# Sorted positions for the first layer's query tiles, and a separate load for the residual, in a two-layer attention kernel

## The diff under test

A second copy of x, `x_tiles`, comes from the host with its positions sorted so that positions t, t + 8, t + 16, ... stand together. `x_raw` is loaded from it, so theta, phi and g have sorted positions, and a query tile is 128 adjacent columns. `x_keep` needs x in its old order: it is loaded by its own DMA from `x` and then scaled in place by ACT. The waits follow: the load of `x_raw` waits for the split and no more for `x_keep`; the load of `x_keep` waits for the last reader of the image before. The scaling moves from step 0 to step 1, and in a trip from step k + 5 to k + 8.

```diff
-KEEP_X = {0: 0, 5: 1, **{LOOP_FROM + PERIOD * (i - 2) + 5: i for i in range(2, B)}}
+FETCH_X = {0: 0, 2: 1, **{LOOP_FROM + PERIOD * (i - 2) + 4: i for i in range(2, B)}}
+KEEP_X = {1: 0, 5: 1, **{LOOP_FROM + PERIOD * (i - 2) + 8: i for i in range(2, B)}}
 LOAD_X = {0: 1, 6: 2, **{LOOP_FROM + PERIOD * (i - 2) + 7: i + 1 for i in range(2, B - 1)}}
...
-                sp.dma_start(x_raw[:, cols(h)], x[0, :, cols(h)]).then_inc(x_first[h], 16)
+                sp.dma_start(x_raw[:, cols(h)], x_tiles[0, :, cols(h)]).then_inc(x_first[h], 16)
...
                 if k in LOAD_X:
                     b = LOAD_X[k]
-                    sp.wait_ge(x_kept, b + it)
-                    sp.dma_start(x_raw[:, :], x[b + it]).then_inc(x_loaded, 16)
+                    sp.wait_ge(x_split, 2 * b + 2 * it)
+                    sp.dma_start(x_raw[:, :], x_tiles[b + it]).then_inc(x_loaded, 16)
+                if k in FETCH_X:
+                    b = FETCH_X[k]
+                    if b == 1:
+                        sp.wait_ge(x_fetched, 16)
+                    if b >= 2:
+                        sp.wait_ge(misc_drained, groups(("z", b - 1, 1), it))
+                    dst = x_keep_0 if b == 0 else x_keep
+                    sp.dma_start(dst[:, :], x[b + it]).then_inc(x_fetched, 16)
...
-                        queries = slice(TPB * h + t, N, KT)
+                        queries = slice((TPB * h + t) * P, (TPB * h + t + 1) * P)
...
             def keep_x(b, it):
-                act.wait_ge(x_split, 2 * b + 2 + 2 * it)
-                if b >= 2:
-                    act.wait_ge(misc_drained, groups(("z", b - 1, 1), it))
+                act.wait_ge(x_fetched, 16 * (b + 1) + 16 * it)
                 dst = x_keep_0 if b == 0 else x_keep
-                nc.scalar.activation(dst[:, :], x_raw[:, :], ACT.Identity, scale=keep[:, 0:1],
+                nc.scalar.activation(dst[:, :], dst[:, :], ACT.Identity, scale=keep[:, 0:1],
                                      bias=keep[:, 1:2]).then_inc(x_kept, 1)
...
-                    if k == 0:
+                    if k == 1:
                         act.wait_ge(keep_made, 2)
...
+        "x_tiles": np.ascontiguousarray(a(x).reshape(B, C, P, KT).transpose(0, 1, 3, 2).reshape(B, C, N)),
```

More of the change, by code:

```diff
@@ L179, with build @@
 SPLIT_COLS = 5 * P
-def build(nc, x, weights_t, columns, qk_bias, g_bias, gates, out):
+def build(nc, x, x_tiles, weights_t, columns, qk_bias, g_bias, gates, out):
     f32, f32r = mybir.dt.float32, mybir.dt.float32r
@@ L297, in build @@
         x_split = sem("x_split")
+        x_fetched = sem("x_fetched")
         x_kept = sem("x_kept")
```

## What the kernel has to compute

```python
# layer 0 (w = 0.5)
theta = _conv1x1(x, theta_w, theta_b).reshape(B, Ch, N)
phi = _conv1x1(x, phi_w, phi_b).reshape(B, Ch, N)
g = _conv1x1(x, g_w, g_b).reshape(B, Ch, N)
scores = jnp.einsum('bcn,bcm->bnm', theta, phi)
attn = jax.nn.softmax(scores, axis=-1)
y = jnp.einsum('bnm,bcm->bnc', attn, g)
y = y.reshape(B, Ch, H, W)          # (N, Ch) memory read as (Ch, H, W)
z = (1.0 - w) * x + w * _conv1x1(y, wz_w, wz_b)
# layer 1, on z: q and k with 16 channels, v with 128
att = softmax(jnp.einsum('bdi,bdj->bij', q, k) / sqrt(16))
out = gamma * jnp.einsum('bcj,bij->bci', v, att)
fused = conv1x1(concatenate([out, z]), Wf) + bf
```

## Where the time went without the edit

| | |
|---|---|
| median of 3 runs | 558.24 us (557.75 to 558.55) |
| span of the profiled execution | 556.1 us |
| busy: PE, PEld, DVE, ACT, POOL | 96%, 83%, 78%, 67%, 55% of the span |
| matmuls | 2933 |
| moved by DMA | 9.21 MB |

### Its profile

The page is one execution under the profiler, slowest core; times in us unless marked ns, Lnnn a source line. Parts: engine busy times, 40 slices in busy tenths (PEclk is TensorE's granted clock), DMA queues, the critical chain, the costliest instruction groups (busy, mean ns, idle before and its releaser), DMA issues.

```text
span 556.1 us, 9700 instructions
## 1 busy us (share of the span) xinstructions
PE 533.2 (96%) x2933; PEld 463.9 (83%) x2933; DVE 432.3 (78%) x633; ACT 372.2 (67%) x668; POOL 303.1 (55%) x288
## 2 busy tenths in 40 slices
PE   7898999999999999999999999999999999899996
PEld 6878787887889888898888988889788998787886
DVE  5947687688787887878877888778887786989973
ACT  5655567567784667657777486765867647778773
POOL 1565257684276742865448752578516681274442
PEclk9999999999999999999999999999999999999999
DMA  3010000001000010001000010000100000000011
GB/s 115 1 38 2 0 1 0 2 2 58 0 21 0 18 38 0 19 0 57 0 0 19 0 57 0 0 19 0 57 0 0 19 1 19 1 2 18 3 39 38
DMA packets 4630, 9.21 MB, mean 17 GB/s; under 512 B 896, under 2 KB 1408, under 8 KB 4608
## 3 DMA queue, kind: packets, MB, share of 16 engines
q1 hardware_dynamic: 4464, 8.80, 4.7%
q10 hardware_dynamic: 144, 0.13, 0.1%
HBM read 4.74 MB, written 4.19 MB: 16 GB/s over the span
## 4 chain that ended last, share of the span: by engine, by line
PE 80%; DVE 7%; ACT 6%; issue 5%; POOL 1%; DMA 1%; ACTq 0%; DVEq 0%
PE trans L485 17%; PE accum L509 9%; PE accum L511 9%; PE accum L510 9%; PE scores L450 5%; PE scores L475 5%; PE scores L451 4%; PE scores L452 4%; PE misc L450 3%; PE misc L452 3%; PE misc L451 3%; PE misc L536 3%; ACT probs L621 2%; DVE pt_lo L753 2%; ACT pt_hi L630 2%
## 5 line engine op out<-in xcount | busy, mean ns | idle before, releaser
L753 DVE TENSOR_TENSOR pt_lo<-trans,pt_hi 128x512 fp32r<-128x512 f32 x256 | 164.6, 685 | 56.4 <-ACT pt_hi L630 54.9
L630 ACT ACTIVATE pt_hi<-trans 128x512 fp32r<-128x512 f32 x256 | 139.7, 597 | 79.2 <-PE trans L485 77.9
L743 DVE TENSOR_REDUCE neg_max<-scores 128x1 f32<-128x1024 f32 x128 | 155.7, 1216 | 2.2 <-PE scores L452 1.3
L621 ACT ACTIVATE probs<-scores,neg_max 128x1024 f32<-128x1024 f32 x128 | 143.8, 1124 | 4.2 <-DVE neg_max L743 3.8
L485 PE MATMUL trans<-ident,probs 128*128 128x128 f32 x1024 | 135.5, 275 | 10.9 <-DVE pt_lo L753 7.2
L485 PEld LDWEIGHTS trans<-ident,probs 128*128 128x128 f32 x1024 | 115.0, 141 | 26.1 <-DVE pt_lo L753 8.4
L450 PE MATMUL scores<-phi_hi,theta_hi 128*128 128x512 f32 x112 | 57.0, 509 | 0.1
L509 PE MATMUL accum<-pt_hi,g_hi 128*128 128x512 f32 x136 | 54.4, 400 | 0.0
L510 PE MATMUL accum<-pt_lo,g_hi 128*128 128x512 f32 x136 | 53.5, 394 | 0.0
L511 PE MATMUL accum<-pt_hi,g_lo 128*128 128x512 f32 x136 | 53.4, 393 | 0.0
L858 POOL TENSOR_TENSOR theta_hi<-proj_full,zero 128x512 fp32r<-128x512 f32 x14 | 14.5, 1038 | 60.2 <-ACT proj_full L649 60.2
(11 more groups left out here) (161 smaller groups left out, 1067.6 us busy)
## 6 DMA issues: line engine op xcount, KB each, us to landing
out_dram<-o_sb SPq DMA_DIRECT2D x15, 256.0 KB, 2.0
x_raw<-x_dram SPq DMA_DIRECT2D x7, 512.0 KB, 3.6
x_raw<-x_dram SPq DMA_DIRECT2D x2, 256.0 KB, 3.7
w_all<-weights_t_dram SPq DMA_DIRECT2D x1, 336.0 KB, 3.8
out_dram<-o_sb SPq DMA_DIRECT2D x2, 128.0 KB, 1.9
w_all<-weights_t_dram ACTq DMA_DIRECT2D x1, 128.0 KB, 3.8
g_bias_rows<-g_bias_dram SPq DMA_DIRECT2D x1, 64.0 KB, 3.4
col<-columns_dram SPq DMA_DIRECT2D x1, 2.5 KB, 3.1
```

The costliest lines, as they stand in the source:

```text
L621: nc.scalar.activation(probs[:, k % 2, :], scores[:, k % 2, :], ACT.Exp, bias=neg_max[:, k % 4:k % 4 + 1], accum_out=row_sum[:, slot(gb), ...
L630: nc.scalar.activation(pt_hi[:, gb % 2, 4 * bank:4 * bank + 4, t * P:(t + 1) * P], trans[:, cols(bank)].rearrange("p (n q) -> p n q", n=4) ...
L743: nc.vector.tensor_reduce(neg_max[:, k % 4:k % 4 + 1], scores[:, k % 2, :], AX.X, ALU.max, negate=True).then_inc(max_ready, 1)
L753: nc.vector.tensor_tensor(pt_lo[at], trans[:, cols(bank)].rearrange("p (n q) -> p n q", n=4), f(pt_hi[at]), ALU.subtract).then_inc(pt_lo_r ...
```

## On the chip

The edit saved 1.5% of the run time.

The changed kernel takes 549.77 us (median of 4 runs, 548.89 to 550.68) against 558.15 us (4 runs, 557.75 to 558.55): a ratio of 0.9848, with 0.9827 to 0.9868 as its 95% interval, or 8.4 us less. The profiled execution took 549.02 us with a span of 547.2 us, 8.9 us less than the 556.1 us of before. The forecast was 10.2 us less.

What follows compares the result with a forecast made beforehand. PE's row of matmuls was taken to bound the kernel (busy 96% of the span); 53 units x 0.20 us = 10.6 us saved, less 0.4 at step 108, gives 558.24 to 548.0 us, range 544.0 to 553.2 for 8 in 10.

Steps and rivals of the forecast that it cites:

- The unit: Six matmuls of a layer-0 unit on PE: 1.67 to 1.47 us, 0.20 us saved, bounds 0 to 0.28.
- Which units count: Layer-0 units whose saving reaches the end: 35 in five trips, 8 behind the loop, 10 ahead, 53 of 64.
- a PE wait at k + 9 to k + 11: Sign in the trip's layer-0 steps: a PE wait there would show the forecast wrong; no size given.
- the small products waiting for their drains: Rival in layer-0 steps: waits for DVE and ACT drains take half the gain, 553.4 us; chance 0.10.
- step 108: Uncovered scaling ahead of pt_hi and exp makes PE's transposes begin 0.4 us later, bounds 0 and 1.26.
- the narrow range: The forecast's own range, 546.5 to 550.5 us, from 0.16 to 0.22 us a unit and 48 to 55 units.
- The eighth unit: Scores of step k + 8 in each trip: their 0.20 us is lost as PE waits 0.20 us longer at the transposes.
- The scaling: ACT's 1.26 us scaling moved: 0 at k + 5, k + 8 and the start, 0.4 us cost in step 108.
- hidden loads: Rival: the weights' step costs PE nothing, only the 0.4 us cost is left, 558.6 us; chance 0.07.
- the steady part alone: Rival in the layer-0 units: only later start-to-start times shrink, 0.07 us a unit, 554.9 us; chance 0.07.
- slower: Rival: ACT waits for the new residual load in five trips and step 108; 566.0 us if 3 us late; chance 0.04.
- The wait in the trip: Rival at k + 8: CAST and x_lo no longer meet, at most 6.3 us more gain, say 544 us; chance 0.10.

Runs made afterwards that it cites:

- step2: Kernel before with query tiles taken at a step of 2 values out of a quarter of the positions: 549.08 us, ratio 0.9841.
- layout_alone: Kernel before with x sorted on the host and contiguous query tiles, nothing else, residual added in sorted positions: 548.69 us, ratio 0.9847.
- loads_alone: Changed kernel with the old order of x and the old step of 8, keeping the second load and moved scaling: 558.26 us, ratio 1.0012.
- early_load: Changed kernel with SP loading x_raw at step k + 4 instead of k + 7, ahead of the trip's first store: 540.88 us, ratio 0.9689.
- split_after_cast: Changed kernel with POOL's split of x waiting in each trip until DVE's CAST of k_op is done: 542.20 us, ratio 0.9706.

## Afterwards

### Why the prediction was right, and where its sum was off

- **The unit**: 0.20 us, right, and by the cause named: 1.67 against 1.47 us, both in the changed kernel and in step2, while phi stayed the same. The rule of the Trainium skill's page "TensorE: Matmul & The Clock Gate" (LDWEIGHTS), by which 128 columns load in one time, would have given no gain and is refuted by 336 against 190 ns. The Trainium skill's note on cachelines in "SBUF — State Buffer" (Door 1) asks for two accesses to a line of 16 bytes, and that fits all four steps: with one or two values of step a load takes 190 and 196 ns, with four and eight, where each value has a line of its own, 322 and 336. The note's figure of four float32 values of step for free, which the prediction took from it, doesn't hold.
- **Which units count** is the term that was mis-sized: 53 were counted, 47 did. Six more are swallowed by ACT's row behind the `qk` product: five at k + 10 and one ahead of the loop (a new wait of some 0.2 us at 79.22, 4.80 us behind the last matmul of such a product at 74.42). The prediction looked for waits in the list of before and took their absence for room. But "PE waits only five times" was wrong: it stood still for 0.3 us at k + 10 in each trip as well, unlisted, with 4.78 us of chain on ACT as the cause. Ahead of the loop there was no wait (80.57 to 80.81, the usual time behind a matmul of 512 columns), but no room either: chain and PE ended together. The prediction had named a PE wait at k + 9 to k + 11 as what would be wrong; as a rival it had thought of the small products waiting for their drains and priced it at half of the gain. What stops PE is the transposes and the value matmul behind ACT's drains, and it takes one unit of eight, 0.20 of 1.40 us in a trip.
- 47 x 0.20 = 9.4, less 0.3 at step 108, is 9.1 us against 8.8 to 8.9 measured. At the start a gain of 0.10 came through instead of 0.20. The rest, some 0.2 us in four trips, lies at k + 8, where the listed wait grew by 0.28 us on average ((6.8 - 5.4) / 5) and not by 0.20. It grew by 0.16 in layout_alone (6.2 us) and by 0.10 in loads_alone, with the old units (5.9 us), so this seems to come with the second load and not with the units; one trace of each is too little to show it. `x_hi` starts 3.51 to 3.77 us behind the issue of the load in the five trips after (mean 3.68) and 3.57 to 3.77 before (3.66), so it is not a slower load.
- Two small slips of the sum itself: its own 48 units of 0.16 us give 551.0 as the upper end of the narrow range, not 550.5, and its own times for step 108 give 477.9 - 477.41 = 0.5 us, not 0.4. Neither changes the outcome.
- **The eighth unit**, swallowed at k + 8: right. In the trip shown PE's wait grew by 0.34 us, 0.20 for the unit and 0.14 for what PE gained in the steps before it and POOL's split of x did not.
- **The scaling**: 0 at k + 5 and 0 at k + 8 held, and step 108 cost 0.31 us for 0.4. At the start it was within the bounds but hardly 0: the transposes of step 4 come at 25.11 in loads_alone for 24.95 before, which is about the 0.10 us that the changed kernel lacks there. That it would cost up to 1.26 us a trip without its cover was only a bound, and a loose one: in early_load it is uncovered and costs nothing.
- **The rivals**: hidden loads and the steady part alone fell with the sextets; slower fell with loads_alone at 1.0012 [0.9999, 1.0025]. The wait in the trip did not go by itself: the CAST starts 0.31 us behind `x_lo` instead of 0.44, and takes 2.37 instead of 2.23 us for it. Made to go in the changed kernel, that wait was worth 1.7 us a trip and not the 1.26 that the rival had.

### What to carry to other kernels

Read a change of weight layout from the start-to-start times of equal groups of matmuls: loads mattered where they outlasted the time from one matmul to the next, here at steps of 16 and 32 bytes and not at 8. Then count the places where it can reach the end, and for each chain that leaves PE and comes back measure its length against PE's own work in between. A list of waits without an entry doesn't show room: here 0.3 us of standing still at k + 10 were not in it, and ahead of the loop both were equal. The start-to-start time, held against that of the same pair elsewhere (0.36 against 0.07 us), shows it. A wait that swallows part of the gain is often worth more than the gain: here a load issued three steps sooner brought about as much again as the change. A residual with its own buffer is what opened that place for the load; but split_after_cast gained as much by one wait on POOL, which needs nothing of the change. Neither was tried on the kernel before, so what the collision costs there, and whether the change is needed to be rid of it, isn't shown.

### What the runs showed of the hardware beyond that

A DVE CAST of 32x512 within SBUF takes 0.42 us alone. When it starts during POOL's `x_lo` it ends 0.27 to 0.29 us behind it, whatever its start: it takes 1.97 to 2.42 us in the trips, and 1.02 to 1.22 us ahead of the loop, where it starts 1.47 us or more into it; `pt_lo` on DVE, with one input in PSUM, took its usual 1.29 us beside the same `x_lo` (split_after_cast, 198.55, `x_lo` from 197.13). A load of 128 weight columns takes 190 ns at a step of 1, 196 at 2, 322 at 4 and 336 at 8 values, so nearly all of the cost comes between 8 and 16 bytes. Once loads are slow, the first matmul behind transposes also holds the next one back by 0.45 instead of 0.32 us.
